# Unread products moved between the waits of a vision tower, and slot positions compared one at a time

**Profiler page.** The page is one execution under the profiler, slowest core; times in us unless marked ns, Lnnn a source line. Parts: engine busy times, 40 slices in busy tenths (PEclk is TensorE's granted clock), DMA queues, the critical chain, the costliest instruction groups (busy, mean ns, idle before and its releaser), DMA issues.

```text
span 382.3 us, 7045 instructions
## 1 busy us (share of the span) xinstructions
PE 327.9 (86%) x2771; PEld 252.1 (66%) x2771; DVE 211.9 (55%) x651; ACT 102.2 (27%) x236; POOL 81.3 (21%) x94
## 2 busy tenths in 40 slices
PE   4887999699799998529999999778688768998995
PEld 4873558665578987415999999634677636666663
DVE  1487609789776553478222122229955983466455
ACT  0025531032534323312223323102544321411100
POOL 4032510056240000007755632401000010000000
PEclk9986999989999999558999999989658775999999
DMA  7996000050000003902899981075000000000001
GB/s 248 276 319 173 0 0 3 2 176 10 3 2 0 2 2 116 326 2 58 269 292 354 305 294 58 33 218 179 2 2 2 5 0 2 0 1 2 0 0 48
DMA packets 21933, 36.15 MB, mean 95 GB/s; under 512 B 2683, under 2 KB 16683, under 8 KB 21771
## 3 DMA queue, kind: packets, MB, share of 16 engines
q1 hardware_dynamic: 19313, 30.78, 25.6%
q0 software_dynamic: 1824, 4.36, 3.7%
q10 hardware_dynamic: 762, 0.54, 0.5%
HBM read 32.67 MB, written 3.13 MB: 94 GB/s over the span
## 4 chain that ended last, share of the span: by engine, by line
PE 61%; DVE 19%; DMA 7%; ACT 4%; issue 4%; SPq 2%; POOL 1%; DVEq 0%; POOLq 0%; ACTq 0%
PE slot L745 7%; PE slot L761 6%; PE slot L665 5%; PE slot L750 4%; DMA slope_sb<-slopes 4%; PE slot L693 4%; PE slot L608 3%; PE slot L574 3%; PE slot L826 3%; PE slot L458 2%; PE slot L670 2%; SPq L933 2%; PE slot L600 2%; PE slot L501 2%; PE slot L385 2%
## 5 line engine op out<-in xcount | busy, mean ns | idle before, releaser
L1029 POOL TENSOR_TENSOR rstd<-var_eps,half_neg 111x3 f32<-111x3 f32 x20 | 17.3, 869 | 162.6 <-DVE var_eps L1406 70.2
L1769 DVE TENSOR_TENSOR area_c<-area_c,slot 128x384 f32<-128x384 f32 x19 | 10.5, 553 | 46.7 <-ACT area_c L1268 46.7
L385 PE MATMUL slot<-ident_bf 128*128 128x512 bf16 x104 | 29.3, 435 | 4.0 <-issue 4.0
L1097 POOL DMA_INDIRECT area_c<-xs_dram,area_d x19 | 20.3, 1068 | 24.8 <-issue 24.8
L1107 POOL DMA_INDIRECT ys_dram<-area_c,area_d x19 | 18.7, 984 | 30.3 <-DVE area_c L1776 29.7
L385 PEld LDWEIGHTS slot<-ident_bf 128*128 128x128 bf16 x104 | 11.1, 110 | 17.6 <-issue 10.2
L693 PE MATMUL slot<-area_b,area_c 128*111 128x192 f32 (+1 forms) x108 | 20.9, 336 | 1.3 <-DVE h L1801 1.3
L665 PE MATMUL slot<-x_t,area_a 128*128 128x333 f32 (+1 forms) x72 | 21.8, 445 | 0.0
L693 PEld LDWEIGHTS slot<-area_b,area_c 128*111 128x111 f32 (+1 forms) x108 | 15.4, 165 | 6.6 <-issue 4.8
L1256 ACT ACTIVATE area_c<-slot,norm_wide_sb 128x128 f32<-128x128 f32 x38 | 11.9, 364 | 28.6 <-PE slot L734 28.6
L1791 DVE TENSOR_TENSOR area_c<-area_c,slot 128x333 f32<-128x333 f32 (+1 forms) x18 | 7.5, 459 | 19.4 <-ACT area_c L1288 19.4
(11 more groups left out here) (280 smaller groups left out, 684.0 us busy)
## 6 DMA issues: line engine op xcount, KB each, us to landing
area_e<-w_gate_up SPq DMA_DIRECT2D x12, 576.0 KB, 6.5
area_a<-w_gate_up SPq DMA_DIRECT2D x7, 576.0 KB, 6.1
area_e<-w_down SPq DMA_DIRECT2D x12, 288.0 KB, 5.4
area_a<-patches SPq DMA_DIRECT2D x6, 336.0 KB, 11.2
area_a<-w_down SPq DMA_DIRECT2D x7, 288.0 KB, 4.5
area_b<-patch_cols SPq DMA_DIRECT2D x2, 999.0 KB, 11.5
area_a<-w SPq DMA_DIRECT2D x1, 1728.0 KB, 10.6
area_b<-w SPq DMA_DIRECT2D x1, 864.0 KB, 11.1
```

What stands on the lines that cost most here:

```text
L385: mm(bank, ident_bf[:], on_tiles(ident_bf[:], 4), start=True, stop=True)
L1029: nc.gpsimd.tensor_tensor(rstd[:, norm, gt(g)], ve[:, norm, gt(g)], half_neg[:, gt(g)], ALU.pow).then_inc(S["norm_rstd"], 1)
L1097: nc.gpsimd.indirect_dma_start(xb[:, n % XB, :], None, xs_dram, bass.IndirectOffsetOnAxis(ap=source_u[:, n:n + 1], axis=0)).then_inc(S[f"b ...
```

**Old kernel.**

| what | value |
|---|---|
| time, median of 3 | 384.43 us (382.29 to 384.77) |
| the profiled execution's own time / its span | 385.47 us / 382.3 us |
| busy: TensorE, VectorE, ScalarE, GpSimd | 86%, 55%, 27%, 21% |
| granted TensorE clock over the span | 0.902 |
| 116 to 149 us, second attention | TensorE without a break but for 0.63 and 0.46 us, clock 1.00 |
| 156 to 174 us, router and slot search | clock 0.50 |
| 178 to 246 us, expert blocks | chain of waits on TensorE, clock 1.00 |
| 274 to 286 us, scores of the third attention and second half of its projections | clock 0.50 |
| 312 to 324 us, into the last expert layer | clock 0.50 |
| `busy` products | 104, 29.3 us, 435 ns each by their records |

**Task.**

```python
h = patch_norm_embed(x) + pos                       # 768 -> 192, layer norms on both sides
h = h + retention(layernorm(h))                     # 12 heads of 16, decay instead of softmax
h = h + softmax_attention(rms_norm(h))              # the second attention: 12 heads of 64, 3 kv heads, causal
logits = rms_norm(h) @ w_router                     # 16 experts, top 2
h = h + sum_e combine[e] * (silu(gate) * up) @ w_down[e]
h = h + bitlinear_attention(h)                      # the third attention: 8-bit rows, ternary weights
h = h + gated_experts(layernorm(h))                 # 8 experts, 2 groups of 4, plus a shared one
```

**Patch.** Unread products are put ahead of the first load's wait (12), ahead of the router's waits (2 for group 1; 5 and 4 ahead of the logits), ahead of the first scores of the third attention (12), and 18 instead of 10 ahead of the last turn of quantised rows. The 3 per tile in the second attention go (18 in all). Patch statistics of group 0 wait for each tile's load instead of all three. The slot positions are compared in 12 operations of 128 elements from a bf16 table instead of one of 1536 from float32, after the block numbers, and the slot product starts with the first of them.

```diff
-            def busy(bank, products):
+            def busy(bank, products, square=None):
+                square = ident_bf if square is None else square
                 for _ in range(products):
-                    mm(bank, ident_bf[:], on_tiles(ident_bf[:], 4), start=True, stop=True)
+                    mm(bank, square[:], on_tiles(square[:], 4), start=True, stop=True)
...
+            slot = take(pe, "embed_rows", ("bias_rows_ready", 1))
+            pe.wait_ge(S["ones_made"], 1)
+            busy(slot[:, 1, :], 12, ones_bf)
             pe.wait_ge(S["ln1_loaded"], 16)
             pe.wait_ge(S["w_patch_loaded"], 16)
-            slot = take(pe, "embed_rows", ("bias_rows_ready", 1))
...
             def turn_probs2(t):
                 slot = take(pe, ("probs_t2", t), ("probs_t2", t + 1))
-                busy(slot[:, 1, :], 3)
                 pe.wait_ge(S["probs_scaled"], t + 1)
...
             for g in range(GROUPS):
+                slot = take(pe, ("m_t", g), ("m_t_ready", 2 * g + 2))
+                busy(slot[:, 1, :], 2 * g)
                 pe.wait_ge(S["x_normed"], 4 + g + 1)
-                rows_to_columns(xr, g, ("m_t", g), "x_turned", ("m_t_ready", 2 * g + 2))
+                rows_to_columns(xr, g, None, "x_turned", slot=slot)
+                slot = take(pe, ("logits0", g), ("logits0_copied", g + 1))
+                busy(slot[:, 1, :], 5 - g)
                 pe.wait_ge(S["m_t_ready"], 2 * g + 2)
-                project_split(m_t, wr0_sb, g, ("logits0", g), "logits0_done", ("logits0_copied", g + 1))
+                project_split(m_t, wr0_sb, g, None, "logits0_done", slot=slot)
...
-            pe.wait_ge(S["slots_found"], 1)
             slot = take(pe, "slot_ids", ("slots_ready", 1))
             for k in range(2):
                 for t in range(TILES):
                     n = k * TILES + t
+                    pe.wait_ge(S["slots_found"], n + 1)
                     last = mm(slot[:, 0, 0:2 * BLOCKS], at_position[0:rows, n, :], ...
...
-                busy(slot[:, 1, :], (50, 0, 0, 10)[n])
+                busy(slot[:, 1, :], (50, 0, 0, 18)[n])
...
             def scores3(t):
                 slot = take(pe, ("score3", t), ("below_max", t + 1))
+                if t == 0:
+                    busy(slot[:, 1, :], 12)
+                    pe.wait_ge(S["qk3_scaled"], 2)
...
             project_ints(0)
-            pe.wait_ge(S["qk3_scaled"], 2)
             scores3(0)
...
-                load(patch_all[:, t, :], patches[t], "patch_loaded0")
+                load(patch_all[:, t, :], patches[t], f"patch_loaded0_{t}")
...
                 for i, t in enumerate(group_tiles(g)):
+                    if loaded:
+                        dve.wait_ge(S[f"{loaded}_{t}"], 16)
                     for p in range(pieces):
                         last = v.bn_stats(...)
...
             after(v.tensor_tensor(in_block[:], on_tiles(const("block_at", ROWS), 2 * TILES),
                                   spread(slot_tile[:, 1, :], BLOCKS), ALU.is_equal))
-            v.tensor_tensor(at_position[:], on_tiles(const("position", ROWS), 2 * TILES),
-                            spread(slot_tile[:, 2, :], BLOCK), ALU.is_equal)
             v.tensor_tensor(block_id[:, :, 0, :], in_block[:], spread(const("id_high", ROWS), BLOCKS), ALU.mult)
-            v.tensor_tensor(block_id[:, :, 1, :], in_block[:], spread(const("id_low", ROWS), BLOCKS),
-                            ALU.mult).then_inc(S["slots_found"], 1)
+            v.tensor_tensor(block_id[:, :, 1, :], in_block[:], spread(const("id_low", ROWS), BLOCKS), ALU.mult)
+            for n in range(2 * TILES):
+                v.tensor_scalar(at_position[:, n, :], position_bf[:], slot_tile[:, 2, n:n + 1], None,
+                                ALU.is_equal).then_inc(S["slots_found"], 1)
```

More of the change, by code:

```diff
@@ L249, in vit_tower @@
         ones_bf = sb("ones_bf", [128, 128], BF16)
+        position_bf = sb("position_bf", [ROWS, BLOCK], BF16)
         hot = sb("hot", [ROWS, 2, TILES, EXPERTS0])
@@ L407, in project_rows, with project_split @@
                 last.then_inc(S[ready], 1)
-            def project_split(lhs, w, g, key, ready, *freed_by):
-                slot = take(pe, key, *freed_by)
+            def project_split(lhs, w, g, key, ready, *freed_by, slot=None):
+                if slot is None:
+                    slot = take(pe, key, *freed_by)
                 tiles = by_tile(slot, w.shape[2])
@@ L1030, in power @@
                                         ALU.pow).then_inc(S["norm_rstd"], 1)
+            nc.gpsimd.memset(ones_bf[:], 1.0).then_inc(S["ones_made"], 1)
             nc.gpsimd.memset(v1_wide[:, TILES * E:], 0.0).then_inc(S["v1_edge"], 1)
-            nc.gpsimd.memset(ones_bf[:], 1.0)
             nc.gpsimd.memset(hot_bf[:, TILES, :], 0.0)
@@ L1058, in _ @@
             nc.gpsimd.tensor_copy(before_bf[:], const("before"))
+            nc.gpsimd.tensor_copy(position_bf[:], const("position", ROWS))
             nc.gpsimd.tensor_copy(ident_bf[:], ident).then_inc(S["masks_made"], 1)
@@ L1390, in after, with statistics @@
                 dve.wait_ge(S["dve_step"], link["n"])
-            def statistics(norm, g, src, square=False, pieces=1, rms=None, plain=True, begun=0):
+            def statistics(norm, g, src, square=False, pieces=1, rms=None, plain=True, begun=0, loaded=None):
                 width = src.shape[2] // pieces
@@ L1432, in _ @@
             last.then_inc(S["w_patch_gained"], 1)
-            dve.wait_ge(S["patch_loaded0"], 16 * GROUP)
-            statistics(LN_PATCH, 0, patch_x[:, gt(0), :], pieces=2)
+            statistics(LN_PATCH, 0, patch_x[:, gt(0), :], pieces=2, loaded="patch_loaded0")
             dve.wait_ge(S["w_sums_done"], 1)
@@ L1712, in spread @@
                 return ap.unsqueeze(2).to_broadcast([ROWS, 2 * TILES, n])
+            dve.wait_ge(S["masks_made"], 1)
             after(v.tensor_tensor(in_block[:], on_tiles(const("block_at", ROWS), 2 * TILES),
                                   spread(slot_tile[:, 1, :], BLOCKS), ALU.is_equal))
-            v.tensor_tensor(at_position[:], on_tiles(const("position", ROWS), 2 * TILES),
-                            spread(slot_tile[:, 2, :], BLOCK), ALU.is_equal)
             v.tensor_tensor(block_id[:, :, 0, :], in_block[:], spread(const("id_high", ROWS), BLOCKS), ALU.mult)
-            v.tensor_tensor(block_id[:, :, 1, :], in_block[:], spread(const("id_low", ROWS), BLOCKS),
-                            ALU.mult).then_inc(S["slots_found"], 1)
+            v.tensor_tensor(block_id[:, :, 1, :], in_block[:], spread(const("id_low", ROWS), BLOCKS), ALU.mult)
+            for n in range(2 * TILES):
+                v.tensor_scalar(at_position[:, n, :], position_bf[:], slot_tile[:, 2, n:n + 1], None,
+                                ALU.is_equal).then_inc(S["slots_found"], 1)
             dve.wait_ge(S["slot_ids_done"], 1)
```

**Outcome.** The edit saved 2.5% of the run time.

The changed kernel took 374.45 us (median, 372.87 to 374.99) beside 383.86 us for the kernel before: ratio 0.9752, 95% interval 0.9706 to 0.9798. Run again later beside two of the experiments, it took 375.97 us beside 383.05 us, ratio 0.9806 (0.9761 to 0.9851). Some executions of either kernel fall into a slower state; the medians count them and the ratios leave them out. By the ratios the gain is 7.4 to 9.5 us.

The account below looks back on a forecast made before the run. Bound by TensorE in the second attention, VectorE in the slot search, and around both by products at half clock. Terms summed to 10.3 us, cut to 8.4 for clock falls: 376.0 us, range 371.0 to 381.0.

Parts of the forecast that it names:

- Second attention: Second attention: three unread products cost about 0.65 us, five of six sets on the path; 3.2 less 0.6 for waits, 2.6 us.
- Router: Router: logits and turns go from half clock to full clock, 1.3 us.
- Slots: Slot search: 1.76 us compare becomes twelve short ones, about 1.1 us in all, with the 1.01 us product beneath; 1.5 us.
- Third attention: Third attention: 12 products keep the clock; VectorE gives back waits of 0.96 and 0.4 us, projections about 0.9; 2.2 us.
- Last turn of quantised rows: Last turn: with 18 products the clock holds past 312 us, speeding seven products and the first projections behind; 2.4 us.
- Start: Start: ScalarE's wait for the decay slopes sets the first projections, so earlier products and statistics buy little; about 0.3 us.
- The discount: Whole kernel: the clock may fall again in the short gaps left, so 8.4 us is taken of 10.3 us.
- The other side: Second attention without 18 products: some 12 us of products at half rate, about 389 us; slower by over 1% had chance 0.04.

**Why the prediction was right, and which of its steps were not.**

The kernel before took 383.86 us and the changed kernel 374.45 us. The main cause of the 7.4 to 9.5 us is shorter work on the path in four places: the 18 unread products taken out of the second attention, where TensorE has almost no wait (3.35 us), 12 put ahead of the first scores of the third attention (1.53 us), 11 put ahead of the router's waits (1.36 us), and the slot product run beneath short compares (1.17 us, or 0.87 where the clock had fallen at the ranks, the products that count tokens per expert), 7.4 us together. A kernel with these four alone took 376.55 us beside 383.05 us for the kernel before (ratio 0.9821, 0.9779 to 0.9863), and the whole change, run beside it, 375.97 us. The first two were also undone alone, and their stages went back to their old length. Router and slots rest on their stages, which repeat in every trace with or without their part (the slots but for 0.3 us of the ranks).

- **Second attention, forecast 2.6 us: 3.35 us, the mechanism right, the size too low.** The forecast read 0.65 us for three unread products from their starts, with five of six sets on the path, and took off 0.6 us for waits that would appear. One did: TensorE waits 0.24 us for VectorE at the first tile, so that set gave 0.20 us and the other five about 3.2 us. The forecast had thus written this set off and then taken the wait off once more; the 0.6 us are the mis-sized term. With the products put back alone the changed kernel took 378.14 us, 3.7 us more, and the stage was 50.88 us again. Taken out of the kernel before alone, they gave the whole 3.35 us in the stage and 2.3 us in the time (ratio 0.9939, 0.9887 to 0.9991).
- **Router, forecast 1.3 us: 1.36 us.** The stage went from 10.91 to 9.55 or 9.56 us in every trace that has these products, since the logits and the turn of its second group run at full clock (the logits' first six products 0.76 instead of 1.30 us).
- **Slots, forecast 1.5 us: 1.17 us, of which a part is not theirs.** The product beneath the compares came as forecast. The mis-sized term is "about 1.1 us in all" for the twelve compares: they took 2.03 us, 169 ns each for 128 elements, against 1.76 us for one of 1536 elements. The short bf16 form is not faster here. The overlap, net of the longer compares, gave 0.50 us (the slot product ends 0.28 us behind the last compare, where it had ended 1.07 us behind VectorE's last result). Another 0.36 us came because GpSimd starts the first gather 0.88 instead of 1.24 us behind the last index; that was not forecast, and its cause stays open. The last 0.30 us are the ranks' products at full clock, seen only in traces with the router's unread products and not in all of them. The Trainium skill, page "VectorE: DVE Perf Modes", section "The TRN2 errata — SBUF-src ops pay a fixed extra latency per instruction", says that operations reading SBUF pay a fixed extra latency per instruction, so that many small tiles cost more than one large one; the 2.03 against 1.76 us agree with it, though the operation and the type changed too.
- **Third attention, forecast 2.2 us: 1.53 us.** Filling the 3.42 us wait with 12 products kept the clock, and the 72 score products went from 6.94 to 3.70 us; VectorE, which had waited only 0.39 and 0.96 us for them, passed on 1.53 us of these 3.2, where the forecast had about 1.35. The 0.9 us for the projections behind did not come: the clock fell right behind the scores (0.50 from 270 to 282 us) and they took 1.88 us as before. Without the 12 products the stage was 11.02 us again.
- **Last turn of quantised rows, forecast 2.4 us: this step failed.** It said that with 18 unread products ahead of this turn (TensorE turns rows into columns) the clock should hold past 312 us. With 10 instead of 18 the changed kernel took 374.72 us, 0.3 us from 374.45 us, and the clock was back at 1.00 by 306 us (with 18 by 303 us) and fell behind 312 us in both. The 18, which began at half clock, end after the rows are ready and delay their turn by 0.95 us against 10. The seven products behind the turn, 3.19 us in the kernel before, took 1.68 us in both. They did so in all five traces with 18 and in three of six with 10, so that a smaller gain in some executions is neither shown nor ruled out. The 1.64 us that the two traces differ by from there on are no evidence for them: over the traces of all these runs that stretch took 95.5 to 99.8 us with the 18 and 96.3 to 100.9 us with 10, so equal code differs by more than 4 us.
- **Start, forecast 0.3 us: nothing measurable.** The new start alone gave a ratio of 1.0026 (0.9989 to 1.0063). The reason given, that ScalarE's wait for the decay slopes sets the first projections, is half right. In the kernel before ScalarE is through with the slopes at 31.10 us and TensorE with the first turn at 31.07 us, so both come together. In eight of eleven traces ScalarE waited 0.18 to 1.26 us for the turn, which hangs on another load: in eight of eleven it starts 9.31 or 9.32 us after GpSimd takes up the class token's rows. Loads set the start either way. The 1.77 us that the first pair of traces shows came with a faster landing of the loads, 21.83 against 26.37 us for the slopes; with the same new start in other executions it was 25.2 to 26.2 us.
- **The discount.** The forecast took 8.4 us of a sum of 10.3 because the clock might fall again in gaps that are left. That is what the scores and the last turn showed. The total is near by offsetting errors, and in that it is luck: one term was too small (second attention, by 0.75 us) and four were too large (last turn, third attention, slots and start, by up to 3.7 us together), and the 1.9 us taken off for the clock cover about half of these.
- **The other side**, that without its 18 products the second attention falls to half clock, did not occur where the products were removed: the clock is 1.00 from 116 to 146 us. A fall at 102 to 106 us cost 1.6 us in one of two traces of the changed kernel, and in three of the eight traces of kernels without these products; the three with them have none. It comes ahead of the first removed set, so the removal of that set can't cause it. What sets it off is open.

**What to carry to other kernels.**

Unread products paid here ahead of a wait longer than they are and with TensorE work on the path behind it: 12 of them, 2.76 us, in a wait of 3.42 us ahead of 72 products. Where TensorE has no wait they cost their full step from start to start, here 0.65 us for three. What a kept clock is worth is bounded by the waits of the next engine on the chain: 3.2 us of faster scores gave 1.5 us, and VectorE's waits for them, 0.39 and 0.96 us, foretold 1.35. A pair of traces does not tell a gain from where the clock happened to fall or the loads to land: take one part alone or take it out, and trust the steps that repeat to a hundredth of a microsecond over traces. Before a wait is taken off a gain, look whether it lies in a part that was not counted anyway.

**What the runs showed that was not expected.**

The same code falls to half clock at different places in different executions. From the turn of group 1's rows in the third attention to the next turn of rows, the kernel before had its clock back from 288 us on and took 22.05 us; with only the start changed, far ahead of it, it took 25.04 us. The Trainium skill, page "TensorE: Matmul & The Clock Gate", section "Part 1: The HAM clock gate (the "warmup" mystery)", says that the gate's own timing does not reset when a kernel starts, so the same kernel speeds up at another product from run to run; two executions of the changed kernel, one with a fall at 102 us and one without, agree with it, though their loads landed at other times too, and no run tells the two apart. Fixed stages beside that are exact: the router took 9.55 or 9.56 us in every trace with its products and 10.91 us in every one without.

The landing of the decay slopes, a load of 5.2 KB issued behind some 5.7 MB of others, moved between 21.83 and 26.37 us over executions with the same list of loads.
